# A last feed-forward chunk in token order, and later steps for batches 2 and 3

### What does this kernel compute?

```python
mod = (_silu(L0_c) @ L0_wmod).reshape(4, 6, 1, -1)
sa, ca, ga, sb, cb, gb = (mod[:, i] for i in range(6))
ga = (2 * (ga >= 0) - 1) * jnp.maximum(jnp.abs(ga), 0.25)
gb = (2 * (gb >= 0) - 1) * jnp.maximum(jnp.abs(gb), 0.25)
h = _layernorm(x) * (1 + ca) + sa
x = x + ga * attention(h, Wq, Wk, Wv)              # one head, softmax(q k^T / sqrt(128)) v
h = _layernorm(x) * (1 + cb) + sb
p = softmax(h @ router_w + router_b)               # 8 experts
w = p kept at the two largest of each token, else 0
shared = gelu(h @ sw1 + sb1) @ sw2 + sb2           # hidden width 256
routed = sum_e w[:, e] * (gelu(h @ rw1[e] + rb1[e]) @ rw2[e] + rb2[e])
return x + gb * (shared + routed)
```

### What was edited?

The last chunk (K = 71) is no longer split in three f32r products. The gate gb of batch 3 is spread over all partitions by one product of ones with a diagonal matrix, and the weights of the last half of the shared expert's second layer are multiplied by it, both during attention. At the end, TensorE multiplies the last chunk's activations, in token order, with these gated weights in four f32 products; VectorE adds x1 to them (`last_half`), while ScalarE evicts the sum of the other 17 chunks; `output_half` adds the two.

Besides, constants and places move: the values of batch 3 go from the first to the second half of their attention step; norm2 of batch 2 goes from the passage between attention and loop to chunks 6 to 9; the transposes of the second norm go from chunk 0 to 11 (batch 2) and from 13 to 19 (batch 3); the router from 8 to 15 and from 17 to 26; ScalarE's norm2 of batch 3 from 8 to 13; the routing steps of batch 2 start at chunk 22, not 21. In attention, scores are issued ahead of the transposes of the first norm. Some waits follow these moves.

```diff
     PLAIN = 2
-    H2_LATE = ((B - 2, 0), (B - 1, 13))
-    LOGITS_LATE = ((B - 2, 8), (B - 1, 17))
-    VALUES_AT = {(1, 0): 0, (3, 0): 1, (HB * 2, HT - 1): 2, (U - 2, 0): 3}
+    H2_LATE = ((B - 2, 11), (B - 1, 19))
+    LOGITS_LATE = ((B - 2, 15), (B - 1, 26))
+    VALUES_AT = {(1, 0): 0, (3, 0): 1, (HB * 2, HT - 1): 2, (U - 2, HT - 1): 3}
     ROUTE_ATTENTION = (6, 6, 7)
-    ROUTE_PASSAGE = (2, 4)
+    ROUTE_PASSAGE = 6
     WEIGHTS_LO = ((), (), (0,), (1,), (2,), (3, 4), (5, 6), ())
     STATS2_LAST = 4
-    NORM2_LAST = 8
+    NORM2_LATE = 6
+    NORM2_LAST = 13
     H2_LO_LATE = ((B - 2, 18), (B - 1, 36))
...
     ROUTE_STEPS = 18
-    ROUTE_FROM = {1: 1, 21: 2, 36: 3}
+    ROUTE_FROM = {1: 1, 22: 2, 36: 3}
     BIAS_AT = 12
...
         acc_ps = bank[6:8]
-        y_last_ps = (a_ps, q_ps)
+        y_last_ps = (a_ps, bank[0])
+        last_ps = (q_ps, acc_ps[0])
...
-                act.wait_ge(accumulated, (b + 1) * NK)
+                act.wait_ge(accumulated, min((b + 1) * NK, B * NK - 1))
                 if b >= 2:
...
                         h2_make(late)
-                split_hi(K)
+                if K < B * NK - 1:
+                    split_hi(K)
                 if NORM2_LAST <= K < NORM2_LAST + T:
...
                     dve.tensor_scalar(gbb2[:], gb, sb2, None, ALU.mult).then_inc(g_cols_steps, 1)
+                    dve.tensor_scalar(gate_diag[:], ident[:], gb[:, B - 1:B], None, ALU.mult).then_inc(gate_diag_ready, 1)
+                if u == 2:
+
+                    dve.wait_ge(gate_row_mm, 1)
+                    dve.wait_ge(w2_in, 16)
+                    dve.tensor_tensor(w2_gated[:], w2_sb[:, 0, (HC - 1) * D:], o_ps[:, 0:D], ALU.mult).then_inc(w2_gated_ready, 1)
                 if u == 3:
...
                     row_sums(u - 2)
-                    route_on(ROUTE_PASSAGE[0])
-                    for t in range(T):
-                        norm2(2, t)
-                    route_on(ROUTE_PASSAGE[1])
+                    route_on(ROUTE_PASSAGE)
                 if u:
...
                 dve.wait_ge(y_transposed, B + h)
+                dve.wait_ge(last_plus_x1_ready, h + 1)
+                dve.tensor_tensor(out_sb[:, (B - 1) % 2, ts], y_last_ps[h][:, 0:HT * P].rearrange("p (t d) -> p t d", t=HT),
+                                  out_sb[:, (B - 1) % 2, ts], ALU.add).then_inc(out_ready, 1)
+
+            def last_half(h):
+
+                ts = slice(h * HT, (h + 1) * HT)
+                dve.wait_ge(last_mm, h + 1)
                 if h == 0 and B > 2:
                     dve.wait_ge(stored[(B - 1) % 2], 16 * ((B - 1) // 2))
-                dve.tensor_tensor(out_sb[:, (B - 1) % 2, ts], y_last_ps[h][:, 0:HT * P].rearrange("p (t d) -> p t d", t=HT),
-                                  x1_sb[:, B - 1, ts], ALU.add).then_inc(out_ready, 1)
+                dve.tensor_tensor(out_sb[:, (B - 1) % 2, ts], last_ps[h][:, 0:HT * P].rearrange("p (t d) -> p t d", t=HT),
+                                  x1_sb[:, B - 1, ts], ALU.add).then_inc(last_plus_x1_ready, 1)
...
                 next(route, None)
-                if K > 1:
+                if 1 < K < B * NK - 1:
                     split_lo(K)
...
                 next(route, None)
+                if NORM2_LATE <= K < NORM2_LATE + T:
+                    norm2(B - 2, K - NORM2_LATE)
                 for late, when in H2_LO_LATE:
...
                     output(b - 1)
+            for h in range(HB):
+                last_half(h)
             for h in range(HB):
...
                     pe.wait_ge(cols_ready, 2)
+                else:
+                    pe.wait_ge(w2_gated_ready, 1)
                 for t in range(HT):
...
+                if b == B - 1:
+                    pe.wait_ge(out_ready, 1)
                 for t in range(T):
...
                 for i in range(HT):
+                    if u < U:
+                        scores(HT * u + i)
                     if i == 0 and first and 0 < b < B - 1:
                         n_transposes(b + 1)
-                    if u < U:
-                        scores(HT * u + i)
                     if u:
...
                     i.then_inc(wv_ga_transposed, 1)
+                if u == 1:
+                    pe.wait_ge(ones_ready, 1)
+                    pe.wait_ge(gate_diag_ready, 1)
+                    pe.wait_ge(wvt_ga_ready, 1)
+                    pe.matmul(o_ps[:, 0:D], ones[:], gate_diag[:], start=True, stop=True).then_inc(gate_row_mm, 1)
                 if u >= 2:
...
                 i = product(acc_ps[b % 2][:], (w2_hi[:, e, cs], w2_lo[:, e, cs]), (t_hi[:, K % SL], t_lo[:, K % SL]),
-                            start=(K % NK == 0), stop=(K % NK == NK - 1))
+                            start=(K % NK == 0), stop=(K % NK == NK - 1 or K == B * NK - 2))
                 i.then_inc(accumulated, 1)
...
                 pe.wait_ge(y_ready, b + 1)
-                pe.wait_ge(logits_turned, B)
+                pe.wait_ge(h2_ready, B)
+                pe.wait_ge(logits_turned, min(b + B - 1, B))
                 if b:
...
+            def last_chunk():
+
+                K = B * NK - 1
+                pe.wait_ge(gelu_ready, K + 1)
+                pe.wait_ge(wst_ready, B)
+                pe.wait_ge(y_ready, B - 1)
+                for t in range(T):
+                    h = t // HT
+                    i = pe.matmul(last_ps[h][:, (t % HT) * D:(t % HT + 1) * D], act_sb[:, K % SL, t * P:(t + 1) * P], w2_gated[:],
+                                  start=True, stop=True)
+                    if t % HT == HT - 1:
+                        i.then_inc(last_mm, 1)
+
             def y_transposes_half(h):
...
                 pe.wait_ge(out_ready, B - 1)
-                pe.wait_ge(logits_ready, B)
                 for t in range(HT):
...
                         router(late)
-                accumulate(K)
+                if K < B * NK - 1:
+                    accumulate(K)
+                else:
+                    last_chunk()
                 if k == BIAS_AT:
...
```

More of the change, by code:

```diff
@@ L90, in adaln_attention_moe @@
         ident = sb("ident", [P, P])
+        ones = sb("ones", [P, P])
+        gate_diag = sb("gate_diag", [P, D])
+        w2_gated = sb("w2_gated", [P, D])
         order = sb("order", [P, E])
@@ L283, in adaln_attention_moe @@
         accumulated = sem("accumulated")
+        ones_ready = sem("ones_ready")
+        gate_diag_ready = sem("gate_diag_ready")
+        gate_row_mm = sem("gate_row_mm")
+        w2_gated_ready = sem("w2_gated_ready")
+        last_mm = sem("last_mm")
+        last_plus_x1_ready = sem("last_plus_x1_ready")
         y_ready = sem("y_ready")
@@ L393, in _ @@
             pool.memset(full(wt_t[:]), 0.0).then_inc(wt_t_zeroed, 1)
+            pool.memset(ones[:], 1.0).then_inc(ones_ready, 1)
             def rsqrt_var(n, b, ves, rss):
```

### Where does the old version spend its time?

The page is one execution under the profiler, slowest core; times in us unless marked ns, Lnnn a source line. Parts: engine busy times, 40 slices in busy tenths (PEclk is TensorE's granted clock), DMA queues, the critical chain, the costliest instruction groups (busy, mean ns, idle before and its releaser), DMA issues. The chain is left out here.

```text
span 165.9 us, 3011 instructions
## 1 busy us (share of the span) xinstructions
PE 157.8 (95%) x818; PEld 124.4 (75%) x818; DVE 142.4 (86%) x391; ACT 132.9 (80%) x251; POOL 48.0 (29%) x60
## 2 busy tenths in 40 slices
PE   7899999998999999899999999999999999999992
PEld 5556688986988876677778877788888888888860
DVE  2798957967898999989689999989999998989842
ACT  3437967898595996899898878899988889988842
POOL 6346066838995202109405800000000000000000
PEclk9999999999999999999999999999999999999999
DMA  5993000000001781049300010188011780010001
GB/s 134 299 424 119 4 0 0 2 4 0 0 0 39 205 276 53 0 143 304 124 0 2 0 63 0 42 267 252 9 65 38 232 296 5 0 65 0 0 4 63
DMA packets 8897, 14.66 MB, mean 88 GB/s; under 512 B 1208, under 2 KB 3664, under 8 KB 8624
## 3 DMA queue, kind: packets, MB, share of 16 engines
q1 hardware_dynamic: 8736, 14.46, 26.6%
q10 hardware_dynamic: 144, 0.00, 0.0%
HBM read 12.63 MB, written 1.84 MB: 87 GB/s over the span
## 5 line engine op out<-in xcount | busy, mean ns | idle before, releaser
L601 ACT ACTIVATE p_sb<-bank,late_sb 128x512 f32<-128x512 f32 x72 | 49.0, 681 | 4.8 <-PE bank L990 4.5
L939 DVE TENSOR_TENSOR t_lo<-pt_sb,t_hi 128x512 fp32r<-128x512 f32 x64 | 43.7, 684 | 2.5 <-ACT t_hi L613 2.4
L613 ACT ACTIVATE t_hi<-pt_sb 128x512 fp32r<-128x512 f32 x64 | 40.2, 628 | 6.2 <-DVE pt_sb L931 5.8
L988 PE MATMUL bank<-t_hi,w_hi 128*128 128x512 f32 x72 | 29.3, 407 | 1.5 <-DVE t_lo L939 1.2
L988 PE MATMUL bank<-h_hi,w_hi 128*128 128x512 f32 x72 | 28.7, 398 | 0.0
L990 PE MATMUL bank<-h_hi,w_lo 128*128 128x512 f32 x72 | 28.3, 393 | 0.0
L990 PE MATMUL bank<-t_hi,w_lo 128*128 128x512 f32 x72 | 28.2, 392 | 0.0
L989 PE MATMUL bank<-t_lo,w_hi 128*128 128x512 f32 x72 | 28.2, 392 | 0.0
L989 PE MATMUL bank<-h_lo,w_hi 128*128 128x512 f32 x72 | 28.1, 391 | 0.0
L931 DVE TENSOR_TENSOR pt_sb<-p_sb,w_sb 128x512 f32<-128x512 f32 x32 | 21.9, 685 | 1.1 <-ACT p_sb L601 0.5
L931 DVE TENSOR_TENSOR pt_sb<-p_sb,wb_even 128x512 f32<-128x512 f32 x32 | 21.9, 684 | 0.5 <-ACT p_sb L601 0.4
(11 more groups left out here) (134 smaller groups left out, 239.2 us busy)
## 6 DMA issues: line engine op xcount, KB each, us to landing
wb_even<-wt_dram SPq DMA_DIRECT2D x16, 256.0 KB, 5.4
w_sb<-wt_dram SPq DMA_DIRECT2D x16, 256.0 KB, 5.3
w_sb<-w SPq DMA_DIRECT2D x2, 1152.0 KB, 8.6
x_sb<-x SPq DMA_DIRECT2D x3, 256.0 KB, 4.9
wt_dram<-wst_t SPq DMA_DIRECT2D x12, 64.0 KB
out<-x_sb SPq DMA_DIRECT2D x3, 256.0 KB, 2.7
early_sb<-early SPq DMA_DIRECT2D x2, 192.0 KB, 3.7
x_sb<-x SPq DMA_DIRECT2D x2, 128.0 KB, 2.2
```

The costliest lines, as they stand in the source:

```text
L601: act.activation(act_sb[:, K % SL], hid_ps[K % AHEAD][:], ACT.Gelu, bias=b1[:, k // HC, k % HC:k % HC + 1]).then_inc(gelu_ready, 1)
L613: act.activation(t_hi[:, K % SL], src[:, K % SL], ACT.Copy).then_inc(t_hi_ready, 1)
L939: dve.tensor_tensor(t_lo[:, K % SL], src[:, K % SL], full(t_hi[:, K % SL]), ALU.subtract).then_inc(t_lo_ready, 1)
L988: pe.matmul(ps, lhs[0], rhs[0], start=start, stop=False)
```

### How fast was the old version?

| | |
|---|---|
| time, median of 3 runs (lowest to highest) | 169.16 us (167.77 to 170.6) |
| the profiled execution's own time | 167.82 us |
| its span in the profile | 165.9 us |
| TensorE busy | 157.8 us (95%) |
| VectorE busy | 142.4 us (86%) |
| ScalarE busy | 132.9 us (80%) |
| GpSimd busy | 48.0 us (29%) |
| TensorE's mean granted clock | 0.998 of full speed |

### What was predicted before the run?

TensorE, 95% busy, was taken as the bound, with VectorE the limit in attention and the passage. 0.2 + 0.5 + 0.55 - 0.2, about 1.1 us, took 169.16 to 168.0 us, range 166.2 to 169.4.

### Did it help?

Run time went up by 1.3%.

The changed kernel took 170.68 us (median of four runs, 170.43 to 172.09), the kernel before 168.75 us beside it: 1.0131 times as long, 95% interval 1.0073 to 1.0189. Run once more with 13 runs of the kernel before, it took 170.62 us, 1.0123 times as long (1.0056 to 1.0189). It is 1.3% slower, where a gain of 0.7% was forecast: still within 2%, but above the forecast's range, which ended at 169.4 us.

What follows compares the result with a forecast made beforehand.

Steps and rivals of the forecast that it cites:

- ScalarE's work at its new places: Feed-forward loop: batch 3's h2 now falls beside batch 0's eviction on ScalarE, near an existing 1.48 us wait; 0.2 us lost.
- The passage: Attention into loop: batch 2's norm2, 1.67 us of VectorE, moves to chunks 6 to 9; 0.5 us gained.
- the values: Attention: moving batch 3's values a step on removes TensorE's 0.78 us wait for batch 0's turned logits; 0.2 us credited.
- The tail: Kernel end: last chunk's products and split leave the chain, f32 products hide beside the eviction; ends about 0.55 us earlier.
- The rival that was named: Loop: batch 2's later routing holds VectorE at its first experts some 2 us beyond the gains; about 170.5 us; slower: 0.02.

### Why was the prediction wrong?

**The main cause.** The change costs time because ScalarE gets 2.65 us more work between the `accumulate` of chunk 10 and that of chunk 35 (35.97 us against 33.32 us before), where TensorE depends on it; this stretch grew from 37.56 to 40.91 us. With three quarters of one moved part, batch 3's norm2 on ScalarE, left out and nothing else touched, that stretch went from 40.89 to 38.73 us and the kernel from 170.62 to 168.13 us; with all of the loop's places put back it took 37.84 us, and the kernel 168.0 us.

The groups of ScalarE's instructions in that stretch show the work (line, operation, tiles, count, busy time and mean ns of one, idle time before). The first two are the pieces of norm2, the third is the high part of h2, the modulated second norm. First the changed kernel, then the one before:

```profile
L560 ACT ACTIVATE n_sb<-n_mid,rstd 128x128 f32<-128x128 f32 x4 | 1.6, 402 | 0.1
L558 ACT ACTIVATE n_mid<-x_sb,mv 128x128 f32<-128x128 f32 x4 | 1.6, 388 | 0.0
L550 ACT ACTIVATE h_hi<-h 128x512 fp32r<-128x512 f32 x2 | 1.3, 632 | 0.1
```

```profile
L548 ACT ACTIVATE n_sb<-n_mid,rstd 128x128 f32<-128x128 f32 x1 | 0.4, 402 | 0.0
L546 ACT ACTIVATE n_mid<-x_sb,mv 128x128 f32<-128x128 f32 x1 | 0.4, 392 | 0.0
L538 ACT ACTIVATE h_hi<-h 128x512 fp32r<-128x512 f32 x1 | 0.6, 632 | 0.0
```

An operation on 128 elements takes 388 to 402 ns here, one on 512 from 628 ns (the split) to 780 ns (h2), so norm2 in eight small pieces is dear: 3.2 us of busy time for one batch. The Trainium skill ("ScalarE: Activation LUTs", "What ACT_TABLE_LOAD costs") gives 280 ns plus 0.833 ns per element for one with a column as bias; that makes 387 ns, an estimate from the page's figures, and the trace agrees: 388 ns for `n_mid`.

**The step that failed: ScalarE's work at its new places, in the sum as "0.2 us lost".** The prediction saw one collision, batch 3's h2 beside batch 0's eviction, and priced it at 0.2 us, without a row that gives this number. Two other moves it put at nothing: moving batch 2's transposes from chunk 0 to 11 takes its h2 along on ScalarE, 1.35 us from chunk 2 to 13, and batch 3's norm2 goes from chunks 8 to 11 to chunks 13 to 16. Up to chunk 10 of the kernel before, VectorE was the limit: TensorE waited 1.0 us for it, while VectorE waited for ScalarE only 0.4 us, so that this work cost next to nothing there. At the new places a chunk's Gelu and split take ScalarE 1.09 us of TensorE's 1.37, and a pair of norm2 pieces adds 0.73: 1.82 us a chunk, for four chunks in a row, behind 1.35 us of h2. At chunk 12 the split was ready (0.6 us after VectorE's part of it begins) 1.12 us before its `accumulate` started, but from chunk 13 to 19 only 0.22 to 0.32 us before; where TensorE stands waiting for the split, as at chunk 21, it is 0.24 us. From chunk 13 to 19 the kernel took 10.66 us, 9.27 us before.

The eviction and h2 that follow then found little lead left: from chunk 20 to 21 it took 2.43 us, with 0.90 us of waiting on TensorE, against 1.39 us before. With three quarters of norm2 left out the splits were ready 1.27 us ahead at chunk 20, and the same step took 1.65 us. So the collision that was priced cost about 0.26 us by itself, close to the forecast; what made it 1.04 us was the work put at nothing, which had used up the lead.

**Part of the stretch's 3.35 us is only moved.** TensorE does 12 more small products there: four transposes of batch 2 and the eight records of its router, 0.35 us for either group, 0.70 us that the stretch before it no longer has. The other 2.65 us equal ScalarE's extra work, but that they match so well is partly chance. What is shown by itself is 2.16 us, by leaving out three quarters of norm2. Batch 2's norm2 and transposes put back early took off 2.36 us (0.35 us of it TensorE's products, and VectorE gained room too), and this together with batch 3's norm2 on GpSimd only 2.84 us: the two pieces of work hurt because they stand together, and taking away either gives most of it back. The moved router, logits and routing have a small part too: from chunk 21 to 35 every kernel that keeps batch 3's places takes 21.40 to 21.42 us, against 20.55 us before and 20.65 us with all places put back. Of these 0.87 us, 0.35 are the products of batch 3's router, which stood ahead of chunk 21 before; what makes the rest was not tried.

**The passage and the values, forecast at 0.5 and 0.2 us.** Moving batch 2's norm2 behind the start of the loop, and batch 3's values half an attention step later, were to gain 0.7 us, and gained about that. The kernel without three quarters of norm2, the same code up to chunk 13 and with first products as quick as in the profile before, reached chunk 10 at 73.31 us, not 74.84: 1.53 us sooner, of which 0.70 us are the moved products and 0.83 us a gain. The values' wait of 0.78 us went, and the maximum that follows it on VectorE came 0.57 us sooner, the last one of attention still 0.36 us.

**The tail, forecast at 0.55 us.** It gave 0.54 us, and in the way described: four f32 products in 1.05 us beside the eviction, and two more additions on VectorE.

**The rival that was named was the wrong one.** The prediction held that the kernel would end slower if VectorE had to wait for the weights of batch 2's later routing. That shows once, as 0.6 us in one trace of the changed kernel, and in another not at all.

**What is not settled.** 1.53 and 0.54 us gained, 3.35 and 0.04 us lost make 1.3 us. Counted from the same maximum in attention (36.31 us before, 37.69 and 38.41 us in the two profiles of the changed kernel) to the end, it is 129.61 us before and 130.90 and 130.93 us after, 1.3 us again, and 128.75 us with three quarters of norm2 left out. The medians differ by 1.9 us, with 1.2 to 3.2 us as the interval. In the profile the rest, 1.4 us, is a slow start, told below. The eight runs of the changed kernel took 170.39 us or more, where its profiled run of 170.47 us less that 1.4 us would be 169.1 us: by the times none of the eight had a quick start. Why is open, since code that is the same up to chunk 13 had one.

### What carries over to other kernels?

When an operation is moved, follow its consumers on the other engines: a transpose that moves takes its eviction along, and the price is set by the idle time of that engine at the new place, not by how busy it is on average (here 80% before, 79% after). Work costs little on an engine that waits for another (next to nothing at the old places here), and up to its full length where it feeds the one that limits (2.08 us of work, 2.16 us of time), above all when several such pieces become neighbours and use up the lead that would have hidden each alone. Check what an otherwise idle engine disturbs before handing it the work: with norm2 on GpSimd a split on VectorE took 1.43 us, not 0.68.

### What did the runs show of the hardware?

GpSimd slowed VectorE: while GpSimd worked on a 128x512 tile (1.36 us, 1.04 us elsewhere in the same program's attention), a VectorE operation on two 128x512 tiles took 1.43 us, not 0.68; during GpSimd's power of a 128x4 tile (1.49 us) it took its usual 0.68 us. The Trainium skill ("GPSIMD Engine Reference", "Specifications") says that GpSimd shares its memory interface with VectorE and contends with instructions that read two tensors from SBUF; the trace agrees for the large tile.

The first products of the kernel took two lengths, and the reason is TensorE's clock. After eight filler products of 3.4 us and about 0.5 us of idle, the six small ones took 1.44 us in one profile of the changed kernel and 0.83 us in that of the kernel without three quarters of norm2, and the next ones differ likewise (timelines of TensorE, the changed kernel first):

```profile
4.82 1.44 PE L1140 MATMUL bank<-silu_twice,early_sb 128*128 128x4 f32 x6 [0.48 <-DMA early_sb<-early]
...
7.62 2.05 PE L1049 MATMUL bank<-ht,g_f 128*128 128x256 f32 x4
```

```profile
4.87 0.83 PE L1142 MATMUL bank<-silu_twice,early_sb 128*128 128x4 f32 x6 [0.53 <-DMA early_sb<-early]
...
6.81 1.20 PE L1051 MATMUL bank<-ht,g_f 128*128 128x256 f32 x4 [0.16 <-ACT ht L496]
```

The granted clock in the profile's clock column reads 1.00, the 2.4 GHz level, from 4.8 to 9 us in both, but in the first nothing was recorded there: the trace's first record of the clock begins at 12.23 us, and at 9.24 to 9.80 us in three more profiles with a slow start, among them the other one of the changed kernel; in the three quick ones it begins at 4.78 to 4.93 us. The profile with the loop's places put back gives the scale. Its granted clock is recorded as 1.00 from 4.17 us, 0.50 (the 1.2 GHz level) from 7.58 us and 1.00 again from 11.00 us, and there a product of 256 columns took 0.38 us at 1.00 and 0.63 us at 0.50, one of 512 columns 0.59 and 1.06 us. In the changed kernel's profile above they took 0.63 and 1.06 us ahead of 12.23 us and 0.59 us for 512 columns after it. So by the lengths the slow start is TensorE at its lower level until the first record; what decides when it rises is not shown, since the same filler products stand ahead of it in all eight profiles.

This moved the maximum of the first scores from 9.1 to 10.7 and 11.4 us, and in the changed code chunk 10 from 73.31 to 74.69 and 75.41 us, 1.38 and 2.10 us later. Two profiles of one kernel, or of one before and one after a change, are best compared from a later common point, as the stretches here are.
